# Sixteen heads of a batch attended in one run of 32 products in a gated cross-attention layer

### What is the reference?

```python
q = (layernorm(x) @ Wq.T)   # (64, 128, 16 heads, 16)
k = (ctx @ Wk.T); v = (ctx @ Wv.T)
scores = einsum('bqhd,bkhd->bhqk', q, k) + bias[None]
scores = where(mask, scores, -1e9)
attn = softmax(scores, axis=-1)
out = einsum('bhqk,bkhd->bqhd', attn, v)
x = x + tanh(g_xattn[0]) * (out @ Wo.T)
# then two experts with shared weights wi, wo and low-rank parts A, B:
for e in range(2):
    inter = relu(h @ wi.T + (h @ A[e].T) @ B[e].T)       # h = layernorm(x)
    ffn = ffn + top_k_values[e] * (inter @ wo.T)
x = x + tanh(g_ffn[0]) * ffn
```

### Which lines change?

Before, the four banks of batch 0 are attended at three places of the step (bank 0; banks 1 and 2; bank 3), and those of batch 1 at two (banks 0 and 1; banks 2 and 3). After it, all four banks of a batch are attended in one run of 16 heads at the place where its last portion stood, and the semaphore `av_done` counts batches and no longer banks. So `exps` of any bank now waits until the whole batch before it is attended. The order of all else is the same.

```diff
             def exps(group, b, j):
                 act.wait_ge(tr_done, k + 1)
-                if from_group(k, 4):
-                    act.wait_ge(av_done, k - 3)
+                if from_group(2 * g + b, 1):
+                    act.wait_ge(av_done, 2 * g + b)
                 act.activation(PT[:, j, :], s_bank[j][:, :], ACT.Exp).then_inc(exp_done, 1)
             def attended(group, b):
-                act.wait_ge(av_done, 8 * g + 4 * b + 4)
+                act.wait_ge(av_done, 2 * g + b + 1)
             def values(group):
-                    dve.wait_ge(av_done, 8 * g - 8)
+                    dve.wait_ge(av_done, 2 * g - 2)
-            def attend(group, b, j):
-                pe.wait_ge(exp_done, 8 * g + 4 * b + j + 1)
-                if j == 0:
-                    if b == 0:
-                        pe.wait_ge(v_evac, g + 1)
-                    if from_group(2 * g + b, 1):
-                        pe.wait_ge(on_done, 2 * g + b)
-                for i in range(4):
-                    ...
+            def attend(group, b):
+                pe.wait_ge(exp_done, 8 * g + 4 * b + 4)
+                if b == 0:
+                    pe.wait_ge(v_evac, g + 1)
+                if from_group(2 * g + b, 1):
+                    pe.wait_ge(on_done, 2 * g + b)
+                for j in range(NBANK):
+                    for i in range(4):
+                        head = 8 * (i // 2) + 2 * j + i % 2
+                        last = nc.tensor.matmul(o_bank[32 * i:32 * i + 32, j * SEQ:(j + 1) * SEQ],
+                                                V[:, par, b, head, :], PT[:, j, i * SEQ:(i + 1) * SEQ],
+                                                start=True, stop=True)
                 last.then_inc(av_done, 1)
@@ the step of TensorE
                     attention_output(near[-3])
-                if near[-2]:
-                    attend(near[-2], 1, 0)
-                    attend(near[-2], 1, 1)
                 if near[-3]:
                     hidden_input(near[-3])
                 if near[-2]:
-                    attend(near[-2], 1, 2)
-                    attend(near[-2], 1, 3)
+                    attend(near[-2], 1)
                 if near[-1]:
                     transpose_scores(near[-1], 0, 0)
...
                     hidden_first(near[-3], 1)
-                if near[-1]:
-                    attend(near[-1], 0, 0)
                 if near[-3]:
                     hidden_second(near[-3], 1)
...
                     hidden_output(near[-3], 1)
-                if near[-1]:
-                    attend(near[-1], 0, 1)
-                    attend(near[-1], 0, 2)
...
                     hidden_output(near[-3], 2)
                     hidden_output(near[-3], 3)
...
                     transpose_scores(near[-1], 1, 0)
-                    attend(near[-1], 0, 3)
+                    attend(near[-1], 0)
                     transpose_scores(near[-1], 1, 1)
```

### Where does the old version spend its time?

One profiled execution on the slowest core, in us unless ns is written; L12 is line 12 of the kernel. 1 busy time (PEld: TensorE's weight loads), 2 busy tenths in 40 slices (PEclk: granted clock), 3 DMA queues, 4 the chain that ended last, 5 costly groups with the idle time before them and its releaser, 6 DMA issues.

```text
span 1074.3 us, 27962 instructions
## 1 busy us (share of the span) xinstructions
PE 1008.8 (94%) x10466; PEld 896.4 (83%) x10466; DVE 731.9 (68%) x1442; ACT 563.7 (52%) x1002; POOL 574.2 (53%) x591
## 2 busy tenths in 40 slices
PE   5789999999999999999999999999999999999976
PEld 3468888898888889888888888888888888889866
DVE  3687776677777667777766767776676777666632
ACT  2155655555565555555555555555565555556443
POOL 5365545556554555655455565555656455565522
PEclk9689999999999999999999999999999999999998
DMA  6411111101111110111111111211112111000000
GB/s 181 152 36 36 56 55 41 55 26 54 44 54 54 39 48 31 54 44 54 52 40 41 37 54 44 54 50 42 34 44 54 44 55 46 30 26 21 11 20 10
DMA packets 54672, 51.65 MB, mean 48 GB/s; under 512 B 4962, under 2 KB 54242, under 8 KB 54626
## 3 DMA queue, kind: packets, MB, share of 16 engines
q1 hardware_dynamic: 53762, 51.01, 15.4%
q10 hardware_dynamic: 864, 0.00, 0.0%
HBM read 42.56 MB, written 8.44 MB: 47 GB/s over the span
## 4 chain that ended last, share of the span: by engine, by line
PE 83%; DVE 7%; ACT 5%; issue 2%; SPq 1%; DMA 1%; POOL 0%; DVEq 0%; POOLq 0%; ACTq 0%
PE y L1192 17%; PE i L1168 17%; PE s L1096 10%; PE i L1019 4%; PE s L1080 4%; PE i L1009 4%; PE i L1180 4%; PE y L1009 4%; PE y L1019 3%; PE y L1028 3%; PE y L1144 3%; PE o L1109 3%; PE s L1073 3%; PE o L1118 3%; DVE XT_lo L753 2%
## 5 line engine op out<-in xcount | busy, mean ns | idle before, releaser
L439 POOL TENSOR_TENSOR T<-T,top 128x512 f32<-128x512 f32 x256 | 265.3, 1047 | 175.0 <-DVE top L737 175.0
L446 POOL TENSOR_TENSOR H_lo<-hf,H_hi 128x512 fp32r<-128x512 f32 x128 | 165.2, 1290 | 142.5 <-ACT H_hi L599 142.5
L728 DVE SCALAR_TENSOR_TENSOR T<-s,rstd,bias 128x512 f32<-128x512 f32 x256 | 187.1, 742 | 3.8 <-PE s L1080 2.0
L737 DVE TENSOR_REDUCE top<-T 128x4 f32<-128x512 f32 x256 | 171.1, 680 | 3.1
L545 ACT ACTIVATE PT<-s 128x512 f32<-128x512 f32 x256 | 149.4, 598 | 25.3 <-PE s L1096 25.3
L1096 PE MATMUL s<-ident,T 128*128 128x128 f32 x1024 | 153.1, 278 | 4.4 <-POOL T L439 4.4
L808 DVE SCALAR_TENSOR_TENSOR hf<-r,val,i 128x512 f32<-128x512 f32 x128 | 95.4, 745 | 89.0 <-ACT i L590 89.0
L1192 PE MATMUL y<-wf_hi,H_lo 128*128 128x256 f32 x512 | 152.5, 298 | 1.8 <-POOL H_lo L446 1.5
L1168 PE MATMUL i<-XT_lo,wi_hi 128*128 128x256 f32 x512 | 146.3, 286 | 0.3
L1168 PE MATMUL i<-XT_hi,wi_hi 128*128 128x256 f32 x512 | 143.6, 280 | 0.0
L1168 PE MATMUL i<-XT_hi,wi_lo 128*128 128x256 f32 x512 | 143.5, 280 | 0.0
(11 more groups left out here) (149 smaller groups left out, 2359.9 us busy)
## 6 DMA issues: line engine op xcount, KB each, us to landing
CT<-ctx_t SPq DMA_DIRECT2D x32, 256.0 KB, 2.8
XL<-x_t SPq DMA_DIRECT2D x32, 256.0 KB, 2.7
XS<-x SPq DMA_DIRECT2D x32, 256.0 KB, 3.0
X<-x SPq DMA_DIRECT2D x32, 256.0 KB, 3.5
out<-X SPq DMA_DIRECT2D x32, 256.0 KB, 2.2
MB<-mask_scratch SPq DMA_DIRECT2D x32, 128.0 KB, 2.9
wi_raw<-wi_t SPq DMA_DIRECT2D x1, 1024.0 KB, 5.4
bias<-bias_scratch SPq DMA_DIRECT2D x4, 256.0 KB, 4.2
```

What stands on the lines that cost most here:

```text
L439: nc.gpsimd.tensor_tensor(T[:, b, j, :, :], T[:, b, j, :, :], top[:, b, j, :].unsqueeze(2).broadcast_to([P, 4, SEQ]), ALU.subtract).then_i ...
L446: nc.gpsimd.tensor_tensor(HS[1][:, 2 * n:2 * n + 2, :], hf[:, n % 2, :].rearrange("p (f t) -> p f t", f=2), HS[0][:, 2 * n:2 * n + 2, :].b ...
L728: nc.vector.scalar_tensor_tensor(out=T[:, b, j, :, :].rearrange("p i k -> p (i k)"), in0=s_bank[j][:, :], scalar=rstd1[:, par, b:b + 1], i ...
L737: nc.vector.tensor_reduce(top[:, b, j, :], T[:, b, j, :, :], AX_X, ALU.max).then_inc(top_done, 1)
```

### How fast was the old version?

| what | value |
|---|---|
| median of 3 runs | 1074.01 us (1073.41 to 1080.53) |
| profiled execution | 1075.99 us, span 1074.3 us |
| mean granted TensorE clock | 0.984 |
| TensorE (PE) busy | 1008.8 us, 94% |
| VectorE (DVE) | 731.9 us, 68% |
| GpSimd (POOL) | 574.2 us, 53% |
| ScalarE (ACT) | 563.7 us, 52% |
| share of the chain that ended last | PE 83%, DVE 7%, ACT 5%, issue 2% |
| attend, L1109 | 90.0 us busy in 2048 instructions of 281 ns |

### Faster or slower?

Change in run time: +1.5%.

| kernel | median | profiled execution, span | ratio to before, 95% interval |
|---|---|---|---|
| before | 1074.54 us (4 runs) | 1075.99 us, 1074.3 us | |
| after | 1091.15 us (1088.66 to 1098.28, 4 runs) | 1098.28 us, 1096.6 us | 1.0154 (1.0113 to 1.0196) |

The account below looks back on a forecast made before the run. The prediction took TensorE, busy 94% of the span, to bound the kernel. It summed 0.66 + 0.05 to 0.1, about 0.7 us a step, times 32 to 22 us: 1096 us, between 1086 and 1103.

Parts of the forecast that it names:

- The first place: Ahead of L1180, 4 products (8 instructions) leave; they filled a wait for ScalarE's relu, so nothing is gained.
- The second place: Ahead of the fourth hidden output, 8 products leave, about 0.6 us; it still waits for GpSimd's low part: nothing gained.
- The last place: Batch 0's run grows from 8 to 32 instructions; 24 more cost 0.66 us a step, with no wait to hide them.
- Batch 1: 16 instructions move behind the transposes of X, adding 0.44 us; L1144's 0.33 us wait takes most: 0.1 us lost.
- The coarser semaphore: ScalarE's exponentials start about 1 us later, estimated to stay just inside their slack before the next scores.
- The sum: Whole kernel: 0.66 + 0.05 to 0.1, about 0.7 us a step, times 32 is 22 us: 1096 us.
- The strongest way to the other side: Releases at both emptied places move forward with TensorE: 0.6 us net a step, 1055 us; chance of faster 0.02.

### Why the kernel is slower, and why the forecast of 1096 us held

**The main cause.** Three of the four portions of batch 0's attention, 24 of TensorE's instructions a step, were moved out of two places where TensorE would otherwise wait, to a place where it does not. At the last place a run of 8 instructions took 0.36 us and the run of 32 takes 1.01 us from its start to the start of what follows: 0.65 us. The step grew from 31.43 to 32.08 us, which is 0.65 us. With batch 0 changed alone the kernel took 1094.4 us and the same 32.08 us a step; with batch 1 changed alone 1074.2 us and 31.43 us.

**The first place, where bank 0 stood, forecast to give nothing back: right.** Behind it stands a product (L1180) that waits for ScalarE's relu. The forecast read that the relu starts as soon as the hidden product before it has ended, so that the attention products between could not delay it. After the change this product waits 0.69 us in the timeline, and its distance from the one before it (L1180 to L1180) is 2.60 us as it was (501.43 to 504.03 before, 512.08 to 514.68 after).

**The second place, where banks 1 and 2 stood, forecast to give nothing back: right.** The fourth hidden output is released by GpSimd's low part, whose chain starts ahead of the removed products. The third output came 0.4 us earlier and the fourth didn't move: 9.65 us from the product behind the first place to it, before and after. With the 24 instructions left out of both places and put nowhere the kernel took 1073.3 us, 0.998 of before: on an engine that is busy 94% of the span, taking work away there won nothing that can be measured.

**The last place, forecast at 0.66 us: right**, and the cost is proportional to the instructions that are added there. 16 instructions moved there added 0.42 us a step (1086.5 us), 24 added 0.65. A run of 8, 16, 24 and 32 takes 0.36, 0.58, 0.79 and 1.01 us. That is 0.22 us for each 8 and, by estimate, 0.14 us for the run as such (0.36 - 0.22), so the shortest portions carry the greatest overhead. The Trainium skill ("TensorEngine Tiling (Array Packing)", section "Tiling Modes", Key Properties) says that changing the tiling mode drains the engine. The fixed 0.14 us fits that, though no run here separates the drain from other costs of a run. By that rule, fewer runs would save time: the kernel after has two fewer for batch 0 and one fewer for batch 1. It saved none, because each run that went had stood in front of a wait.

**Batch 1, forecast at 0.05 to 0.1 us lost a step: this term was too large.** It is 0.0: with batch 1's move alone a step stayed at 31.43 us. Its 16 instructions left a wait for VectorE's sum of X and landed in front of a wait for VectorE's low part (L1144). The forecast took the idle time of the matmul's row, 0.33 us, for all the room there. The row of its weight load shows more (timeline of PEld, kernel before):

```profile
528.88 0.19 PEld L1144 LDWEIGHTS y<-XT_lo,la_hi 128*128 128x128 f32 x1 [0.57 <-DVE XT_lo L753]
```

The run grew by 1.01 - 0.58 = 0.43 us. This fits into 0.57 us and not into 0.33. The starts agree: from the transposes of T to the product that waits it was 528.88 - 527.90 = 0.98 us before, and is 508.19 - 507.64 = 0.55 us after, 0.43 less. VectorE's low part, in the kernel before and then in the one after (timelines of VectorE):

```profile
528.14 0.69 DVE L753 SCALAR_TENSOR_TENSOR XT_lo<-XT_hi,y 128x512 fp32r<-128x512 f32 x1 [1.46 <-ACT XT_hi L567]
```

```profile
507.44 0.69 DVE L753 SCALAR_TENSOR_TENSOR XT_lo<-XT_hi,y 128x512 fp32r<-128x512 f32 x1 [1.46 <-ACT XT_hi L567]
```

It ends at 528.83 and 508.13 us, and the product starts 0.05 and 0.06 us behind it: VectorE still sets its start. The room was thus at least 0.43 us; how much of the other 0.14 is left was not tried. The idle time of a matmul's row starts at the modelled end of the matmul before it, and matmuls overlap, so it shows less than what can be put in.

**The coarser semaphore, forecast to start ScalarE's exponential about 1 us later and to stay within its slack: right.** It started 1.0 us later against the run. With the new order and a semaphore that counts banks as before the kernel took 1091.3 us and 32.08 us a step, while that exponential waited 0.28 instead of 0.88 us.

**The sum.** The forecast had 0.7 us times 32, 22 us. Between the first and the last sum of X there are 31 steps, which took 963.1 us before and 982.8 us after. The last of them has no attention of batch 0 and did not grow (25.82 and 25.80 us); the other 30 grew by 19.7 us, 0.66 each. The two groups ahead of the first sum count for less: the first one's 32 instructions stand in one run in the kernel before already (timeline of PE, 62.22 us). So the forecast was a little high, by the term of batch 1 and by one or two steps. The median rose by 16.6 us, with an interval of 12 to 21 that holds the 19.7 and not the forecast's 22; with batch 0 changed alone it rose by 18.9 us and with the new order and the old semaphore by 17.5, each against the kernel before measured beside it. The rest lies ahead of the first sum of X at least in part, and that stretch varies from one execution to the next: the first sum came at 86.5 us before and 88.6 us after, but at 82.6 us with the same order and the old semaphore, where the granted clock from 40 to 60 us was 0.85, 0.57 and 0.88. How the difference divides is not resolved. The causes at the three places of batch 0 were borne out.

**The strongest way to the other side**, that both releases move forward with TensorE and the kernel ends at 1055 us, did not happen: with even the moved work gone the fourth output came 9.66 us behind the product that follows the first place, where it was 9.65.

### What carries over to other kernels?

Where an engine works in program order, as TensorE does here, a piece of independent work costs nothing in front of a wait that is long enough for it, and its full length elsewhere. So before portions are merged, look for each of them at what the next instruction waits for and whether that release hangs on the engine itself; the three portions here looked like overhead and were filling. Read the room from the row of the weight load or from the starts, not from the matmul's row: in front of the fourth output the matmul's row showed no idle time and the load's 0.22 us, and 8 more instructions, 0.22 us, went in for nothing; in front of L1144 they showed 0.33 and 0.57, and 0.43 went in. Where a loop's body holds several steps, compare whole bodies: here neighbouring steps differ by 0.1 to 0.2 us, up to a third of the effect.

### What did the runs show of the hardware that was not expected?

The two steps of the loop's body are not alike although they hold the same instructions. VectorE's copy of V stands idle for 0.37 us with nothing to wait for in every second step of the kernel before and of the one after (timeline of VectorE, kernel before):

```profile
429.76 0.69 DVE L783 COPY V<-i 128x512 f32<-128x512 f32 x1 [0.37 <-issue]
...
460.83 0.66 DVE L783 COPY V<-i 128x512 f32<-128x512 f32 x1
```

It comes once per pass of the loop, at the first instruction of VectorE's step. TensorE's first instructions of such a step come later too: from the transposes at the end of one step to the values of the next (L1028 at 425.86 to L1019 at 427.21) it is 1.35 us, and 458.62 - 457.39 = 1.23 us in the other step. That the jump back causes both is the likely reading, but it was not tried. In the kernel before, the sums of X are some 31.5 and 31.35 us apart in turn; TensorE's 0.12 us would be most of that, so VectorE's idle time is not shown to make the steps unlike.
